# Output stage's rows turned one block later, first maxima in halves, one buffer for the stage's inputs

**Trace summary.** One profiled execution on the slowest core, in us unless ns is written; L12 is line 12 of the kernel. 1 busy time (PEld: TensorE's weight loads), 2 busy tenths in 40 slices (PEclk: granted clock), 3 DMA queues, 4 the chain that ended last, 5 costly groups with the idle time before them and its releaser, 6 DMA issues. The chain is left out here.

```text
span 1675.7 us, 25951 instructions
## 1 busy us (share of the span) xinstructions
PE 1484.9 (89%) x8924; PEld 999.3 (60%) x8924; DVE 1018.9 (61%) x1829; ACT 755.4 (45%) x1771; POOL 323.5 (19%) x399
## 2 busy tenths in 40 slices
PE   6899999999998686589999999986967889999993
PEld 5677777787786443234444444432336767888882
DVE  6637528428334579667777777664415756658776
ACT  3512412422321243047777777754744433555543
POOL 3100100100010334000000000000006567305236
PEclk9999999999998888589999999997989879999997
DMA  4000100100101275542423424381035514435434
GB/s 141 26 26 1 50 25 0 50 25 0 51 13 49 78 260 183 154 138 72 110 76 88 99 69 105 86 274 43 21 132 170 167 50 138 158 105 173 137 100 128
DMA packets 101542, 157.95 MB, mean 94 GB/s; under 512 B 14348, under 2 KB 76172, under 8 KB 97852
## 3 DMA queue, kind: packets, MB, share of 16 engines
q1 hardware_dynamic: 95148, 139.75, 27.7%
q0 software_dynamic: 6144, 16.79, 3.2%
q10 hardware_dynamic: 144, 0.02, 0.0%
HBM read 89.97 MB, written 66.06 MB: 93 GB/s over the span
## 5 line engine op out<-in xcount | busy, mean ns | idle before, releaser
L1086 DVE TENSOR_REDUCE sm_mx<-sm_psMax 128x2 f32<-128x1024 f32 (+3 forms) x384 | 354.1, 954 | 161.6 <-PE sm_psMax L1180 82.7
L1143 ACT ACTIVATE pt<-sm_psS 128x512 f32<-128x512 f32 (+3 forms) x768 | 340.3, 494 | 163.8 <-PE sm_psS L1237 127.5
L1234 PE MATMUL sm_psS<-sm_qs,sm_ks 99*128 99x512 bf16 (+3 forms) x768 | 229.1, 331 | 29.8 <-DMA sm_qs<-sm_mt 26.7
L1177 PE MATMUL sm_psMax<-sm_ks,sm_qs 96*128 96x512 bf16 (+3 forms) x768 | 215.9, 344 | 27.6 <-DMA sm_vp<-v_rows 21.8
L1234 PEld LDWEIGHTS sm_psS<-sm_qs,sm_ks 99*128 99x128 bf16 x768 | 72.5, 97 | 192.8 <-ACT pt L1143 122.1
L1218 PE MATMUL sm_psO<-pt,sm_vp 128*32 128x512 f32 (+3 forms) x1536 | 163.7, 499 | 0.4 <-ACT sm_yb L1125 0.4
L1177 PEld LDWEIGHTS sm_psMax<-sm_ks,sm_qs 96*128 96x128 bf16 x768 | 73.1, 101 | 84.0 <-issue 27.4
L527 PE MATMUL psX<-kx,qf 128*128 128x256 f32 x512 | 116.5, 390 | 0.0
L475 PE MATMUL psX<-xs,kf 128*128 128x257 f32 x512 | 115.9, 380 | 0.0
L527 PEld LDWEIGHTS psX<-kx,qf 128*128 128x128 f32 x512 | 100.3, 196 | 15.2
L1237 PE MATMUL sm_psS<-sm_mask_t,sm_ident 128*128 128x128 bf16 x512 | 108.0, 221 | 0.0
(11 more groups left out here) (263 smaller groups left out, 2842.7 us busy)
## 6 DMA issues: line engine op xcount, KB each, us to landing
x_slots<-sm_clear SPq DMA_DIRECT2D x2, 4864.0 KB, 21.6
ex_xg<-x_slots SPq DMA_DIRECT2D x76, 128.0 KB, 2.1
y_slots<-ex_y_rows SPq DMA_DIRECT2D x76, 128.0 KB
v_rows<-lp_vs SPq DMA_DIRECT2D x4, 2048.0 KB, 10.6
sm_vp<-v_rows SPq DMA_DIRECT2D x16, 512.0 KB
y_cols<-sm_yb SPq DMA_DIRECT2D x32, 256.0 KB, 3.7
rt_yT<-y_cols SPq DMA_DIRECT2D x8, 1024.0 KB, 6.0
k_parts<-lp_part SPq DMA_DIRECT2D x24, 256.0 KB, 2.4
```

The lines of the kernel that those rows point to most:

```text
L1086: dve.tensor_reduce(mx[par][:, part, i, 2 * jj:2 * jj + 2], psA[u % 2][:, :, 0:w], AX.X, ALU.max).then_inc(max_used, 1)
L1143: nc.scalar.activation(pt[:, k % 3, j, 0:n], psB[(k * GH + j) % 3][:, 0:n], ACT.Exp).then_inc(e_ready, 1)
L1177: last = pe.matmul(psA[u % 2][:, a, 0:w], q[0:QK_ROWS, j, i * P:(i + 1) * P], kk[0:QK_ROWS, j, part * HALF:part * HALF + w], start=True, s ...
L1234: done = pe.matmul(psB[(k * GH + j) % 3][:, 0:n], ks[g][:, j, i * P:(i + 1) * P], qs[g][:, j, q0:q0 + n], start=True, stop=not diagonal)
```

**Timings so far.**

| | us |
|---|---|
| median of 3 runs | 1676.43 (1674.55 to 1677.23) |
| the profiled execution, its own time | 1677.47 |
| its span in the profile | 1675.7 |
| TensorE busy | 1484.9 (89%) |
| VectorE busy | 1018.9 (61%) |
| ScalarE busy | 755.4 (45%) |
| GpSimd busy | 323.5 (19%) |

**Reference program.**

```python
# x: [4, 1024, 256], 16 heads of 16 columns (8 of them rotary), latent width 64
def mla(xn, ...):
    kv_lat, q_lat = xn @ W_kvd, xn @ W_qd
    ...
    scores = jnp.einsum('bqhd,bkhd->bhqk', qq, kk) * scale
    scores = jnp.where(causal[None, None], scores, jnp.finfo(scores.dtype).min)
    probs = jax.nn.softmax(scores, axis=-1)
    y = jnp.einsum('bhqk,bkhd->bqhd', probs, v).reshape(B, S, H)
    return y @ W_o
x = x + mla(rmsnorm(x, w_ln1), ...)
x = x + moe(rmsnorm(x, w_ln2), ...)   # router: logits = xn @ W_router + routing_bias; sigmoid; top 2
x = _layernorm(x1 + x)
```

**Modification.** It does five things.

- The loads of the first three head groups are issued at three points of the projections: group 0 ahead of the stores of the third batch, group 1 (with the rows of ones) between the third and the fourth, group 2 after the fourth. Before, all three stood between the third and the fourth.
- The maxima of the first group are negated, turned, copied and sent in two halves. The first half goes after the first eight units and is sent in four transfers of ScalarE's queue; the attention's steps 0 to 3 wait for it alone, and step 4 for the second half.
- One buffer of 32 KB a partition lives for the whole kernel. It holds, one after the other, the linear attention's q features, the projections' parts and turned rows, the output stage's inputs (y of the first block, the raw weights, W_o, router, scale, bias) and the experts' rings.
- So the output stage's first inputs, without the residual rows, are loaded during the last batch of the softmax attention, after its second group.
- In the output stage TensorE turns the normalised rows of block t behind the output product of block t + 1; ScalarE copies them ahead of that block's squares, and VectorE normalises before it adds the router's bias.

```diff
+        early(sp, 0)
         batch(B - 2, True)
-        early(sp)
+        early(sp, 1)
         batch(B - 1, True)
+        early(sp, 2)
...
-    def load_first(sp):
-        sp.wait_ge(const_ready, 8)
-        for i in range(NG):
-            sp.dma_start(ks[i][QK_ROWS:ROWS], ones[:].unsqueeze(1).broadcast_to([ROWS - QK_ROWS, GH, S])).then_inc(ones_ready, DMA)
-        for g in range(3):
-            load(sp, 0, g)
+    def load_first(sp, g):
+        load(sp, 0, g)
+        if g == 1:
+            sp.wait_ge(const_ready, 10)
+            for i in range(NG):
+                sp.dma_start(ks[i][QK_ROWS:ROWS], ones[:].unsqueeze(1).broadcast_to([ROWS - QK_ROWS, GH, S])).then_inc(ones_ready, DMA)
...
+            if g == 1:
+                sp.wait_ge(y_out[0], NG * DMA + 1)
+                inputs.load(sp)
...
-            pool.tensor_tensor(neg[par][:].rearrange("p (j i) -> p j i", j=GH), zero[:].rearrange("p (j i) -> p j i", j=GH),
-                               mx[par][:, 0].rearrange("p i j -> p j i"), ALU.subtract).then_inc(neg_step, 1)
-            pool.wait_ge(neg_step, done(1))
-            pool.tensor_tensor(nb[par][:, HI], neg[par][:], zero[:], ALU.add).then_inc(neg_step, 1)
-            pool.wait_ge(neg_step, done(2))
-            pool.tensor_tensor(rem[par][:], neg[par][:], nb[par][:, HI], ALU.subtract).then_inc(neg_step, 1)
-            pool.wait_ge(neg_step, done(3))
-            pool.tensor_tensor(nb[par][:, MID], rem[par][:], zero[:], ALU.add).then_inc(neg_step, 1)
-            pool.wait_ge(neg_step, done(4))
-            pool.tensor_tensor(nb[par][:, LO], rem[par][:], nb[par][:, MID], ALU.subtract).then_inc(neg_step, 1)
-
-        negate(0, 0, 0)
...
+            out = [nb[par][:, c].rearrange("p (j i) -> p j i", j=GH) for c in range(3)]
+            parts(par, slice(0, GH * ST), slice(0, ST), out, neg_step, done)
+
+        def parts(par, cols, tiles, out, step, done):
+
+            def by_head(t):
+                return t[:, cols].rearrange("p (j i) -> p j i", j=GH)
+            minus, rest, none = by_head(neg[par]), by_head(rem[par]), by_head(zero)
+            pool.tensor_tensor(minus, none, mx[par][:, 0, tiles].rearrange("p i j -> p j i"), ALU.subtract).then_inc(step, 1)
+            pool.wait_ge(step, done(1))
+            pool.tensor_tensor(out[HI], minus, none, ALU.add).then_inc(step, 1)
+            pool.wait_ge(step, done(2))
+            pool.tensor_tensor(rest, minus, out[HI], ALU.subtract).then_inc(step, 1)
+            pool.wait_ge(step, done(3))
+            pool.tensor_tensor(out[MID], rest, none, ALU.add).then_inc(step, 1)
+            pool.wait_ge(step, done(4))
+            pool.tensor_tensor(out[LO], rest, out[MID], ALU.subtract).then_inc(step, 1)
+
+        first_parts = nb[0][:].rearrange("p c n -> p (c n)").rearrange("p (x j c i) -> p x c j i", x=2, j=GH, c=3)
+        pool.wait_ge(max_used, FIRST_UNITS + 2)
+        parts(0, slice(0, MCOLS), slice(0, ST // 2), [first_parts[:, 0, c] for c in range(3)], neg_step, lambda n: n)
+        pool.wait_ge(mx_ready, 1)
+        parts(0, slice(MCOLS, GH * ST), slice(ST // 2, ST), [first_parts[:, 1, c] for c in range(3)], neg_step, lambda n: 5 + n)
...
+        def send_first(half, src, landed):
+
+            tiles = slice(half * HALF, half * HALF + HALF)
+            for j in range(GH):
+                at = (half * GH + j) * 12
+                act.dma_start(qs[0][QK_ROWS:ROWS, j, tiles], src[at:at + 12, :]).then_inc(landed, DMA)
+
+        act.wait_ge(mt_ready, 1)
+        nc.scalar.copy(mt[1][:], psM[0:QK_ROWS, 0, 0:P]).then_inc(mt_copied, 1)
+        act.wait_ge(mt_copied, 1)
+        send_first(0, mt[1], m_half_in)
         copy_maxima(0, -1)
-        act.wait_ge(mt_copied, 1)
-        for part in range(3):
-            act.dma_start(qs[0][QK_ROWS + part:QK_ROWS + part + 1].rearrange("p h (i t) -> p (h i) t", t=P),
-                          mt[0][part * 32:(part + 1) * 32, :]).then_inc(m_in, DMA)
+        act.wait_ge(mt_copied, 2)
+        send_first(1, mt[0], m_in)
...
+            if u == FIRST_UNITS + 4 and b == 0 and g == 0:
+                pe.wait_ge(mt_copied, 1)
...
         for u in range(UN):
+            if u == FIRST_UNITS + 4:
+                pe.wait_ge(neg_step, 5)
+                pe.wait_ge(max_used, FIRST_UNITS + 5)
+                pe.matmul(psM[0:QK_ROWS, 0, 0:P], nb[0][:].rearrange("p c n -> p (c n)"), ident[:],
+                          start=True, stop=True).then_inc(mt_ready, 1)
             unit(0, 0, u)
...
-                if k == 0:
-                    pe.wait_ge(m_in, at(b, g, 3 * DMA, 3 * DMA))
+                if first and g == 0 and k == 0:
+                    pe.wait_ge(m_half_in, GH * DMA)
+                if k == (4 if first and g == 0 else 0):
+                    pe.wait_ge(m_in, at(b, g, 3 * DMA, GH * DMA))
...
+def output_inputs(nc, ctx, flat, y_dram, W_o, w_ln2, W_router, routing_bias, Wg_s, Wu_s, Wd_s):
+
+    def sem(name):
+        return ctx.enter_context(nc.semaphore("rt_" + name))
+
+    used = 0
+
+    def part(n):
+        nonlocal used
+        t = flat[:, used:used + n]
+        used += (n + 7) // 8 * 8
+        return t
+
+    yT = part(NG * HALF).rearrange("p (g t) -> p g t", t=HALF)
+    w_raw = part(6 * DC * D).rearrange("p (i j c n) -> p i j c n", j=3, c=DC, n=D)
+    wo = part(DC * D).rearrange("p (c n) -> p c n", n=D)
+    wr = part(DC * ER).rearrange("p (c n) -> p c n", n=ER)
+    ln2, rb = part(DC), part(ER)
+    x2s, yn = (part(TT * D).rearrange("p (s d) -> p s d", d=D) for _ in range(2))
+    y_in, w_in, raw_in = sem("y_in"), sem("w4_in"), [sem(f"raw_in{i}") for i in range(2)]
+
+    def load(sp):
+        sp.dma_start(yT, y_dram.rearrange("b h g p t -> (b h) p g t")[0]).then_inc(y_in, DMA)
+        sp.dma_start(wo, W_o.rearrange("(c p) n -> p c n", p=P)).then_inc(w_in, DMA)
+        sp.dma_start(wr, W_router.rearrange("(c p) n -> p c n", p=P)).then_inc(w_in, DMA)
+        sp.dma_start(ln2, w_ln2.rearrange("(c p) -> p c", p=P), allow_slow_non_contiguous=True).then_inc(w_in, DMA)
+        sp.dma_start(rb, routing_bias.partition_broadcast(P)).then_inc(w_in, DMA)
+        for j, w in enumerate((Wg_s, Wu_s, Wd_s)):
+            sp.dma_start(w_raw[:, 0, j], w.rearrange("(c p) n -> p c n", p=P)).then_inc(raw_in[0], DMA)
+
+    return OutputInputs(yT, w_raw, wo, wr, ln2, rb, x2s, yn, y_in, w_in, raw_in, load)
...
             first(0, 0)
             for t in range(NBLK):
-                last = t == NBLK - 1
+                if t >= 1:
+                    second(t - 1, t * 4)
                 squares(t)
-                if not last:
+                if t < NBLK - 1:
                     first(t + 1, t * 4 + 2)
                 if t == ROUTE_AT:
                     route.shares(act, 0)
-                second(t, t * 4 + (2 if last else 4))
                 high(t)
+            second(NBLK - 1, NBLK * 4 - 2)
...
                 dve.wait_ge(x1_in[t % 2], (t // 2 + 1) * DMA)
+                if t >= 1:
+                    dve.wait_ge(xn_ready, t * TT)
...
                 sum_x(t)
+                norm(t)
                 if t >= 1:
                     logits(t - 1)
-                norm(t)
...
+            def turn_rows(t):
+                for i in range(2):
+                    pe.wait_ge(xn_ready, t * TT + 2 * (i + 1))
+                    if t < NBLK - 1:
+                        pe.wait_ge(t_used, t * 4 + (i + 3))
+                    turn(psT[i], xn_all[:, t * TT + 2 * i:t * TT + 2 * i + 2, :])
...
+                if t >= 1:
+                    turn_rows(t - 1)
                 if not last:
                     outputs(t + 1)
                 if t >= 1:
                     router(t - 1, False)
                 if t == ROUTE_AT + 1:
                     route.ranks(pe, 0, psR)
-                for i in range(2):
-                    pe.wait_ge(xn_ready, t * TT + 2 * (i + 1))
-                    if not last:
-                        pe.wait_ge(t_used, t * 4 + (i + 3))
-                    turn(psT[i], xn_all[:, t * TT + 2 * i:t * TT + 2 * i + 2, :])
+            turn_rows(NBLK - 1)
             router(NBLK - 1, True)
...
+        rows = flat.rearrange("p (n d) -> p n d", d=D)
+        yg, rows = rows[:, 0:GRING], rows[:, GRING:]
+        xg, rows = rows[:, 0:XRING], rows[:, XRING:]
+        y, rows = rows[:, 0:YRING], rows[:, YRING:]
+        sg, h, dl = (rows[:, 2 * i:2 * i + 2] for i in range(3))
...
+    with ExitStack() as whole:
+        qf = whole.enter_context(nc.sbuf_tensor("qf", [P, PAIRS, S], F32))
+        flat = qf[:].rearrange("p a s -> p (a s)")
+        inputs = output_inputs(nc, whole, flat, y_cols, W_o, w_ln2, W_router, routing_bias, Wg_s, Wu_s, Wd_s)
```

More of the change, by code:

```diff
@@ L723, in gpsimd @@
     def gpsimd(pool, early):
-        pool.memset(vs[:], 0.0).then_inc(vs_ready, 1)
-        pool.wait_ge(vs_ready, 1)
-        pool.memset(vs[:, :, :, :, MHD], 1.0).then_inc(vs_ready, 1)
+        pool.memset(vs[:], 0.0).then_inc(const_ready, 1)
+        pool.wait_ge(const_ready, 8)
```

(106 more changed lines are left out.)

44 lines of the change are left out of this document (17 added, 27 removed).

**After the run.**

| | before | after |
|---|---|---|
| median, us | 1675.49 (1674.02 to 1677.23, 4 runs) | 1647.20 (1645.33 to 1652.10, 4 runs) |
| profiled execution, its own time | 1677.47 | 1645.33 |
| span in the profile | 1675.7 | 1643.6 |

The account below looks back on a forecast made before the run. TensorE standing still for other than its own work, with nothing filling the gaps, was taken as the cost. Terms 11 + 4.5 + 7.5 + 8 = 31 us, plus 1 us for the clock, gave 1644 us, range 1630 to 1659.

Parts of the forecast that it names:

- four terms: Waits at first maxima, attention's first product, output stage's start and its blocks: 11 + 4.5 + 7.5 + 8 = 31 us.
- The clock's 1 us: TensorE's clock may give a little more as the gaps shrink; 1 us added.
- The first maxima: After the projections, loading group 0 before the third batch's stores lets maxima start where VectorE ends: 11 us gained.
- The output stage had waited for its inputs: Start of the output stage: with its inputs loaded during the attention, waits of 4.6 and 2.9 us go, 7.5 us.
- The halves of the first maxima: Attention's first product: sending the needed half first removes 5.61 us, less about 1 us for extra transposition and copy: 4.5 us.
- the fourth term: Output stage's blocks: normalised rows, turned behind the next output product, are there except in the last block: 8 us gained.
- The counter-case: Projections: early q and k loads hold back the last two batches' stores, adding 46 us: 1690 us; slower given 0.03.

**Why the prediction was right, and one of its terms too large.**

The forecast was 1644 us, 32 us less: 31 from four terms and 1 from a faster clock. Measured were 1647.2 us, 28.3 us less. In the profiles the four places gave 11.0, 5.1, 9.1 and 3.2 us, 28.4 together, so two terms that came out larger than forecast (by 0.6 and 1.6 us) hid part of the one that was too large. The clock's 1 us can't be read off by itself; the experts, where nothing changed, took 314.0 us in both.

- **The main cause is that transfers were moved ahead of the places that waited for them.** The first maxima had waited for loads queued behind other stores: 11.00 us of idle VectorE, forecast as 11 us. They vanished, and with these loads put back the wait was 10.40 us and the kernel's ratio to before 0.0056 (9.4 us) higher. The output stage had waited for its inputs: forecast 7.5 us, seen 9.1. TensorE's stops of 8.62 and 2.93 us went (the first left 4.03 us for the stage's own start), and with the inputs put back the ratio was 0.0054 (9.0 us) higher.
- **The halves of the first maxima: right in size.** TensorE had waited 5.61 us for the negated maxima; sending the half that is needed first was forecast at 4.5 us, and 5.1 us were seen. The halves alone give all of it: with the loads put back late and the halves kept, the stretch from the first maxima to the attention's first product was 33.8 us, as short as after (38.9 before). The early loads alone give 2.2 of it: with the maxima sent whole and the loads early the wait was 3.42 us. The kernel's time didn't show these 2.9 us: its ratio was 0.0006 higher, inside the interval.
- **The step that failed is the fourth term: "Turned behind the next output product, they are there: 8 us."** TensorE had waited 10.8 us in the output stage for normalised rows, and 8 of them were forecast to go. The rows were there (the waits became 2.6 us), but the stage got only 3.2 us shorter in the profile, and 4 us in the mean of four kernels with that order, which scatter from 0 to 7; with the order alone undone the time rose by 0.0020 of before, 3.4 us, inside the intervals. A wait was taken as a price, though other waits stood close behind it. The same edit put the normalising on VectorE right beside GpSimd's scaling of the weights: its 32 instructions went from 421 to 538 ns in the mean, and VectorE's busy time in the stage from 65.2 us to between 68.9 and 70.0 in the four kernels. In blocks 5 and 6 of the stage's eight, where the routing also runs on VectorE, TensorE waited 4.5 and 3.8 us for y divided by the softmax sum (3.0 and 1.0 before). In the blocks before them VectorE still waited for the residual rows (10.8 us in the profile of after, 9.0 to 13.2 in the four kernels); with these rows asked for earlier, blocks 1 to 4 were about 3 us shorter than in the mean of five kernels. How the missing 4 us divide between the two isn't shown.
- **How much blocks 5 to 7 lost was partly chance.** They were 6.7 us longer than before in the profile of after and 6.2 in one more kernel, but only 1.1 and 1.0 us in two others with the same code there. One thing that differed is which small steps of VectorE fell beside GpSimd's: a step that lasted 2106 ns in the profile of after lasted 575 ns with the maxima sent whole, while the one of 2382 ns was as long in all four. In the kernel before three others had lasted 1899, 1854 and 1187 ns.
- **That GpSimd's work holds VectorE up is shown.** With its work on three experts' weights nearly left out, blocks 5 and 6 fell from 34.1 to 23.9 us and the kernel to 1639.6 us, 9.4 us less by the ratios. No engine had waited long for GpSimd there; VectorE's own instructions got shorter, by 8.3 us. The kernel before took 29.9 us for these blocks, so it had holds of this kind as well. The Trainium skill, SBUF — State Buffer, section "SBUF: two separate sides", states that VectorE and GpSimd share a pair of ports under "an exclusive lock, not a bandwidth split", and that this holds for VectorE's instructions in a two-port mode or with two SBUF inputs. The trace agrees: the routing step with two SBUF inputs ended 0.13 us after GpSimd's instruction, a reduction with one input took its usual 0.27 us beside GpSimd's next one, and the groups that read PSUM kept their 424 and 417 ns. By that rule the new place of the normalising could have been seen to cost something before the run.
- In the last block ScalarE now copies turned rows ahead of the squares; its squares ended 9.7 us after the block's first output product began, 6.5 us in the kernel before. Part of it is the product itself: 6.51 us against 5.05. With the maxima sent whole and the same order here, the product took 3.70 us, the squares ended after 6.9 us and the block took 19.4 us in place of 21.5 (19.0 before). So the order of the last block costs little; most of its loss in the profile of after varies from kernel to kernel.
- **The counter-case, 1690 us with stores held back by the early loads, didn't come.** The loads of group 0 took 3.8 us to issue in the gap ahead of the third batch (in the full queue three loads of this kind had taken 11.53 us), and the projections took 114.4 us up to the first maxima instead of 125.4. 3.8 us of the profile's 32.1 fell before any changed instruction: six other kernels with the same code there began the projections between 557.4 and 560.2 us, 558.6 with after in the mean, against 559.9 before. So most of them are scatter; whether the 1.3 us that are left belong to the change isn't shown.

**What to carry to other kernels.**

A transfer that an otherwise idle moment waits for is worth its whole wait when it is issued earlier, if the queue has a gap there; this held twice, to within 2 us. An engine's wait inside a steady loop is worth less than it reads: look for what ends next, here VectorE and the transfer of the residual rows, and give the term no more than that leaves. When an edit moves a VectorE instruction that reads only SBUF, look up what GpSimd does at its new place: no list of waits names it, and either may be held. In the profile of after a GpSimd step of 0.20 us lasted 1.07 us beside VectorE's sum of two SBUF tensors. Stage times from one profile each scatter by several us here, so a term of this size needs several kernels.

**What the runs showed that was not expected.**

- A VectorE step of 275 ns lasted 2382 ns because a GpSimd instruction had begun 0.10 us before it. Nothing in the list of waits shows this: it counts as busy time. It is found by comparing the durations of one instruction's copies. VectorE's busy time in the output stage rose from 65.2 to 69.8 us for the same instructions.
- The granted clock in the output stage rose where TensorE stood less: blocks 1 and 4 of after ran at 1.00 in 10.3 and 10.5 us, where blocks 1 to 4 of before ran at 0.87 to 0.93 in 12.8 to 13.2 us.
- Three transfers of 8 KB on ScalarE's queue landed in 5.1 us in the median while SyncE's stores were under way, and in 3.7 us with SyncE's queue empty; ScalarE took 3.32 and 1.89 us to issue them. That the stores were the reason is the likely reading, not tested by itself.
